# Four consecutive tokens in a partition, with the order of time restored by the copies of x and y

### What is the reference?

```python
# x: [8, 1024, 256], one layer of time mixing, one of channel mixing, one mixture of experts
def _time_mix(xn, Wr, Ww, Wk, Wv, Wo, time_decay):
    r = jax.nn.sigmoid(jnp.einsum('bsd,ed->bse', xn, Wr))
    w = -jnp.exp(jnp.einsum('bsd,ed->bse', xn, Ww))
    k = jnp.einsum('bsd,ed->bse', xn, Wk)
    v = jnp.einsum('bsd,ed->bse', xn, Wv)
    ewk = jnp.exp(w + k)
    decay = jnp.exp(time_decay)
    def step(carry, inp):                       # a scan over the 1024 tokens of a sequence
        num, den = carry
        e, vt = inp
        num = decay * num + e * vt
        den = decay * den + e
        return ((num, den), num / (den + WKV_EPS))
    ...
    return jnp.einsum('bsd,ed->bse', r * wkv, Wo), final_state

def _channel_mix(xn, Wkey, Wval, Wrec):
    k = jnp.square(jax.nn.relu(jnp.einsum('bsd,fd->bsf', xn, Wkey)))     # 1024 wide
    return jax.nn.sigmoid(jnp.einsum('bsd,ed->bse', xn, Wrec)) * jnp.einsum('bsf,df->bsd', k, Wval)

def _L0_ffn_ref(x, expert_sel, keys, values):
    gates = jax.nn.sigmoid(jnp.einsum('nd,ed->ne', xt, expert_sel))
    sel_val, sel_idx = jax.lax.top_k(gates, 4)                           # 4 of 32 experts
    gate_full = jnp.zeros_like(gates).at[jnp.arange(N)[:, None], sel_idx].set(sel_val)
    scores = jax.nn.relu(jnp.einsum('nd,edf->nef', xt, keys)) * gate_full[:, :, None]
    return jnp.einsum('nef,efv->nv', scores, values).reshape(B, S, -1)

h = _layernorm(x)                               # then, inside: h + time_mix(LN(h)), + channel_mix(LN(.))
x = x + _L0_attn_ref(h, ...)
x = x + _L0_ffn_ref(_layernorm(x), expert_sel, keys, values)
```

### What was edited?

Partition p of a tile of 512 tokens now holds the tokens 4p to 4p+3, where it held p, p+128, p+256 and p+384. One row of a transfer becomes 4 KB for x, residual and resid (1 KB before), 8 KB for the expert rows (4 KB before) and 2 KB for the output (1 KB before). The transposes still give the columns by group, so the ScalarE and VectorE copies of x out of PSUM read with a step of 128 elements and write in the order of time; those of y read in the order of time and write with that step. The routing's output row numbers are worked out anew in the setup (five small operations in place of one copy). Sizes, sums and the number of instructions elsewhere stay.

```diff
--- before.py
+++ after.py
@@ -79,6 +79,16 @@
     if isinstance(count, int) and count <= 0:
         return
     eng.wait_ge(sem, count)
+
+
+def in_time(columns):
+
+    return columns.rearrange("c (p j) -> c p j", j=J)
+
+
+def by_group(columns):
+
+    return columns.rearrange("c (j p) -> c p j", j=J)
 
 
 def program(nc, x, w_time, w_out, w_rec, w_key, w_val, ln_params, decay_in, sel_in, expert_in,
@@ -232,9 +242,11 @@
     slot_f = sb("slot_f", [P, J * TOPK])
     slot = sb("slot", [P, 2, J * TOPK], U32)
     out_row = sb("out_row", [P, J, TOPK])
+    row_step = sem("row_step")
     expert = sb("expert", [P, J, TOPK])
     full_before = sb("full_before", [P, E])
     shift = sb("shift", [P, E])
+    row_shift = shift[:, 0:1]
     full_from = sb("full_from", [P, E])
     over = ksq[:, 3, 0:J * E].rearrange("p (j e) -> p j e", j=J)
 
@@ -342,7 +354,7 @@
         @block.sync
         def _(sp):
 
-            sp.dma_start(x_sb[:, 0], x[0:TILE, :].rearrange("(j p) d -> p j d", p=P)).then_inc(x_loaded[0], 16)
+            sp.dma_start(x_sb[:, 0], x[0:TILE, :].rearrange("(p j) d -> p j d", p=P)).then_inc(x_loaded[0], 16)
             for name, to, source in (("decay", decay[:], "decay_in"), ("ln", ln[:], "ln_params"),
                                      ("t", raw_t[:], "w_time"), ("consts", consts[:], "consts_in"),
                                      ("o", raw_o[:], "w_out"), ("k", raw_k[:], "w_key"),
@@ -361,11 +373,11 @@
 
                     after(sp, xx_ready, t)
                     sp.dma_start(x_sb[:, 1 - p], x[bass.ds((t + 1) * TILE, TILE), :]
-                                 .rearrange("(j p) d -> p j d", p=P)).then_inc(x_loaded[1 - p], 16)
+                                 .rearrange("(p j) d -> p j d", p=P)).then_inc(x_loaded[1 - p], 16)
                 if has_v:
                     after(sp, x1_ready, t - 1)
                     sp.dma_start(residual[bass.ds((t - 2) * TILE, TILE), :]
-                                 .rearrange("(j p) d -> p j d", p=P), xp[:, p]).then_inc(x1_stored[p], 16)
+                                 .rearrange("(p j) d -> p j d", p=P), xp[:, p]).then_inc(x1_stored[p], 16)
 
                 if isinstance(t, int) and t == NT:
 
@@ -604,7 +616,8 @@
             def hi1(tile):
                 for k in range(KD):
                     act.wait_ge(t1_ready, 2 * tile + k + 1)
-                    act.activation(xn1t_hi[:, k, :], ps[:, TR + k, :], ACT.Copy).then_inc(hi1_ready, 1)
+                    act.activation(in_time(xn1t_hi[:, k, :]), by_group(ps[:, TR + k, :]), ACT.Copy
+                                   ).then_inc(hi1_ready, 1)
 
             def ln_apply(n, dst, src, tile, ready):
 
@@ -727,7 +740,8 @@
                 if has_t:
                     for m in range(KD):
                         act.wait_ge(yprod_ready, 2 * t + m + 1)
-                        act.activation(y_hi[:, m, :], th_r[:, m, :], ACT.Copy).then_inc(yhi_ready, 1)
+                        act.activation(by_group(y_hi[:, m, :]), in_time(th_r[:, m, :]), ACT.Copy
+                                       ).then_inc(yhi_ready, 1)
                 square(6)
                 square(7)
 
@@ -769,7 +783,8 @@
             def lo1(tile):
                 for k in range(KD):
                     dve.wait_ge(hi1_ready, 2 * tile + k + 1)
-                    dve.tensor_tensor(xn1t_lo[:, k, :], ps[:, TR + k, :], xn1t_hi[:, k, :].bitcast(F32),
+                    dve.tensor_tensor(in_time(xn1t_lo[:, k, :]), by_group(ps[:, TR + k, :]),
+                                      in_time(xn1t_hi[:, k, :].bitcast(F32)),
                                       ALU.subtract).then_inc(xn1t_ready, 1)
 
             def split(hi, lo, raw, n):
@@ -824,10 +839,16 @@
                     dve.wait_ge(loaded["consts"], 16)
                     dve.tensor_copy(tri_bf[:], consts[:, C_TRI:C_TRI + P])
                     dve.tensor_copy(list_end[:], consts[:, C_LIST:C_LIST + E])
-                    dve.tensor_copy(out_row[:], consts[:, C_OUTROW:C_OUTROW + J * TOPK]
-                                    .rearrange("p (j k) -> p j k", j=J))
 
                     split(wo_hi, wo_lo, raw_o, 1)
+
+                    dve.tensor_scalar(row_shift[:], consts[:, C_OUTROW:C_OUTROW + 1], -float(SPACED), float(J - 1),
+                                      ALU.add, ALU.mult).then_inc(row_step, 1)
+                    dve.wait_ge(row_step, 1)
+                    for j in range(J):
+                        ins = dve.tensor_scalar(out_row[:, j, :], consts[:, C_OUTROW + j * TOPK:C_OUTROW + (j + 1) * TOPK],
+                                                row_shift[:], float(j * TOPK * (P - 1)), ALU.add, ALU.subtract)
+                    ins.then_inc(row_step, 1)
                 def x1_sum():
 
                     dve.wait_ge(xx_ready, V + 1)
@@ -920,7 +941,8 @@
                     if has_t:
                         for m in range(KD):
                             dve.wait_ge(yhi_ready, 2 * t + m + 1)
-                            dve.tensor_tensor(y_lo[:, m, :], th_r[:, m, :], y_hi[:, m, :].bitcast(F32),
+                            dve.tensor_tensor(by_group(y_lo[:, m, :]), in_time(th_r[:, m, :]),
+                                              by_group(y_hi[:, m, :].bitcast(F32)),
                                               ALU.subtract).then_inc(y_ready, 1)
 
                 for m in range(KD):
@@ -1328,8 +1350,9 @@
             sp.wait_ge(y_done, NSTEPS)
             for n in range(RESID_PIECES):
                 groups = slice(n * RESID_PIECE, (n + 1) * RESID_PIECE)
-                sp.dma_start(resid[:, groups, :], residual[n * RESID_PIECE * P:(n + 1) * RESID_PIECE * P, :]
-                             .rearrange("(g p) d -> p g d", p=P)).then_inc(resid_loaded[n > 0], 16)
+                sp.dma_start(resid[:, groups, :].rearrange("p (t j) d -> p t j d", j=J),
+                             residual[n * RESID_PIECE * P:(n + 1) * RESID_PIECE * P, :]
+                             .rearrange("(t p j) d -> p t j d", p=P, j=J)).then_inc(resid_loaded[n > 0], 16)
 
         @block.tensor
         def _(pe):
@@ -1469,6 +1492,15 @@
     sum_step = sem("sum_step")
     ADDS = TOPK * GROUPS
     assert DEPTH * GROUPS == RESID_PIECE
+    HALVES = J // GROUPS
+
+    def tile_of(r, ring):
+
+        return ring * (DEPTH // HALVES) + r // HALVES
+
+    def of_tile(r):
+
+        return slice(r % HALVES * GROUPS, (r % HALVES + 1) * GROUPS)
 
     with nc.Block() as block:
         def loop(eng, step):
@@ -1482,10 +1514,9 @@
         @block.sync
         def _(sp):
             def step(i, r, ring):
-                tokens = GROUPS * P
                 after(sp, sum_step, ADDS * (i - DEPTH + 1))
-                sp.dma_start(ye[:, r], expert_rows[bass.ds(i * (tokens * TOPK), tokens * TOPK), :]
-                             .rearrange("(g p k) d -> p g k d", p=P, k=TOPK)).then_inc(ye_loaded[r], 16)
+                sp.dma_start(ye[:, r], expert_rows[bass.ds(tile_of(r, ring) * (TILE * TOPK), TILE * TOPK), :]
+                             .rearrange("(p g k) d -> p g k d", p=P, k=TOPK)[:, of_tile(r)]).then_inc(ye_loaded[r], 16)
 
             loop(sp, step)
 
@@ -1512,7 +1543,8 @@
         def _(act):
             def step(i, r, ring):
                 act.wait_ge(sum_step, ADDS * (i + 1))
-                act.dma_start(out[bass.ds(i * (GROUPS * P), GROUPS * P), :].rearrange("(g p) d -> p g d", p=P),
+                act.dma_start(out[bass.ds(tile_of(r, ring) * TILE, TILE), :]
+                              .rearrange("(p g) d -> p g d", p=P)[:, of_tile(r)],
                               resid[:, bass.ds(i * GROUPS, GROUPS), :]).then_inc(stored, 16)
 
             loop(act, step)
```

### Where does the old version spend its time?

One profiled execution on the slowest core, in us unless ns is written; L12 is line 12 of the kernel. 1 busy time (PEld: TensorE's weight loads), 2 busy tenths in 40 slices (PEclk: granted clock), 3 DMA queues, 4 the chain that ended last, 5 costly groups with the idle time before them and its releaser, 6 DMA issues. The chain is left out here.

```text
span 1379.9 us, 30666 instructions
## 1 busy us (share of the span) xinstructions
PE 1136.2 (82%) x8007; PEld 1042.2 (76%) x8008; DVE 1018.8 (74%) x2346; ACT 800.2 (58%) x1489; POOL 821.0 (59%) x902
## 2 busy tenths in 40 slices
PE   7699999999999999999998922999999999990000
PEld 6588898889888988888887811999999999990000
DVE  4789888988898888889887574565656666650999
ACT  3468556855685666567655551677777777770000
POOL 1623666866676686668665574577777777772000
PEclk9799999999999999999999855899999999995555
DMA  6001121221222121212211836566666666649998
GB/s 217 0 16 32 62 70 56 78 72 52 76 73 73 46 84 61 79 44 86 69 59 51 322 126 176 157 201 194 196 189 197 192 192 192 198 140 306 412 413 329
DMA packets 119840, 192.81 MB, mean 140 GB/s; under 512 B 17378, under 2 KB 93420, under 8 KB 118384
## 3 DMA queue, kind: packets, MB, share of 16 engines
q1 hardware_dynamic: 82672, 114.03, 25.9%
q0 software_dynamic: 26112, 67.68, 13.4%
q10 hardware_dynamic: 11008, 10.52, 2.3%
HBM read 101.09 MB, written 95.26 MB: 142 GB/s over the span
## 5 line engine op out<-in xcount | busy, mean ns | idle before, releaser
L1451 POOL DMA_INDIRECT expert_rows<-y,dest x288 | 285.9, 993 | 120.9 <-issue 85.6
L1180 POOL DMA_INDIRECT lists<-rows,slot x256 | 293.3, 1146 | 74.8 <-issue 71.3
L1356 PE MATMUL ps<-xt_hi,keys 128*128 128x128 f32 x1152 | 226.1, 283 | 0.0
L1356 PEld LDWEIGHTS ps<-xt_hi,keys 128*128 128x128 f32 x1152 | 190.7, 196 | 0.0
L1427 DVE TENSOR_TENSOR xt_lo<-ps,xt_hi 128x512 fp32r<-128x512 f32 x144 | 99.6, 692 | 111.8 <-ACT xt_hi L1384 110.6
L1356 PE MATMUL ps<-xt_lo,keys 128*128 128x128 f32 x576 | 160.6, 279 | 0.0
L582 PE MATMUL ps<-wv_hi,k_hi 128*128 128x256 f32 x512 | 147.6, 288 | 2.0 <-DVE k_lo L892 2.0
L584 PE MATMUL ps<-wv_lo,k_hi 128*128 128x256 f32 x512 | 144.9, 283 | 0.0
L586 PE MATMUL ps<-wv_hi,k_lo 128*128 128x256 f32 x512 | 144.8, 283 | 0.0
L1504 DVE SCALAR_TENSOR_TENSOR resid<-ye,gates,resid 128x256 f32 (+1 forms) x256 | 101.7, 479 | 34.3 <-DMA ye<-expert_rows 33.8
L1396 ACT ACTIVATE y<-ps 128x512 f32<-128x512 f32 x144 | 86.1, 598 | 69.7 <-PE ps L1372 69.4
(11 more groups left out here) (202 smaller groups left out, 3412.3 us busy)
## 6 DMA issues: line engine op xcount, KB each, us to landing
xr<-lists SPq DMA_DIRECT2D x288, 130.0 KB
ye<-expert_rows SPq DMA_DIRECT2D x32, 1024.0 KB, 20.8
x_sb<-in_x SPq DMA_DIRECT2D x16, 512.0 KB, 3.8
residual<-xp SPq DMA_DIRECT2D x16, 512.0 KB, 4.6
experts_raw<-in_expert_in SPq DMA_DIRECT2D x8, 1024.0 KB, 16.6
resid<-residual SPq DMA_DIRECT2D x4, 2048.0 KB, 16.3
out_dram<-resid ACTq DMA_DIRECT2D x32, 256.0 KB, 8.4
expert_rows<-y,dest POOLq DMA_INDIRECT x288
```

The lines of the kernel that those rows point to most:

```text
L1180: pool.indirect_dma_start(lists, bass.IndirectOffsetOnAxis(ap=slot[:, q, n:n + 1], axis=0), rows[:, q, n // TOPK, :], None).then_inc(held_ ...
L1356: mm = pe.matmul(ps[:, H + q % HBANKS, c], keys[:, q, s, half, k * DE:(k + 1) * DE], m[:, q, k, c], start=n == 0, stop=n == 3 * KD - 1)
L1451: pool.indirect_dma_start(expert_rows, bass.IndirectOffsetOnAxis(ap=dest[:, r, s:s + 1], axis=0), y[:, r, s, :], None, bounds_check=OUT_RO ...
```

### How long did it take before?

| | |
|---|---|
| median of 3 runs | 1383.65 us (1377.24 to 1383.79) |
| the profiled execution | 1381.79 us, span 1379.9 us |
| granted clock of TensorE, mean | 0.911 |
| TensorE busy | 1136.2 us (82%) |
| VectorE busy | 1018.8 us (74%) |
| ScalarE busy | 800.2 us (58%) |
| GpSimd busy | 821.0 us (59%) |
| DMA packets | 119840, of which 93420 under 2 KB |

### What was predicted before the run?

TensorE, busy 48.7 of 51 us, was the tight engine in a tile; VectorE set the last stage's pace. 1383.65 - 4.2 + 0.5 = 1379.95 us, rounded to 1379.5 with a slightly faster first load of x; range 1371 to 1389.

### What happened to the run time?

The kernel needs nearly the same time, 0.47% more.

The changed kernel takes 1385.10 us (median of 28 runs, 1379.49 to 1391.53); the kernel before takes 1378.72 us in the same comparison (28 runs, 1373.58 to 1384.92). The ratio is 1.0047, 95% interval 1.0035 to 1.0059: the change makes the kernel 0.47% slower, about 6.4 us.

What follows compares the result with a forecast made beforehand.

Steps and rivals of the forecast that it cites:

- The hand-over to the last stage: Before the last stage's first addition, loading 9.44 MB at 413 instead of 348 GB/s was to save 4.2 us.
- The price of the step: In the first stage, stepped copies and subtractions of x and y were to take about 0.43 us more each.
- so the 1.7 us fit: Mixing tile: 1.7 us more on VectorE and ScalarE was to fit, as VectorE idles 2.39 us before xp.
- 0.5 us charged for leaks: First stage: added copy time reaching TensorE was to cost 0.5 us in all.
- The check made for y_lo: In one first-stage tile, y_lo is finished at 416.8 us and used at 421.5 us.
- The strongest way to slower: Steps across PSUM adding 2 us to each of VectorE's four operations: 2.8 us over in 16 tiles, about 1425 us.
- within 0.5%: Whole kernel: time within 0.5% of before, chance 0.53; faster by more 0.30, slower by more 0.17.

### Why was the prediction wrong?

**The main cause of the outcome.** The change makes the kernel 0.47% slower (interval 0.35 to 0.59%) because the copies that restore the order of y for the output product write SBUF in steps. With these two copies written contiguously, which leaves y in the order of time, and all else of the change kept, the kernel took 1373.25 us, 0.37% less than before; the stepped copies therefore cost about 11.6 us, and the rest of the change gives about 5 us. The larger part of the cost is indirect. In 6 of the first 13 routed tiles one of GpSimd's scatters to the lists takes 4.9 to 5.3 us instead of about 1, while VectorE runs six operations with two SBUF inputs; GpSimd's multiplication into chosen queues behind it, VectorE waits 4.4 us for that, and the next tile is 1.1 to 1.8 us late, 9.1 us in all. With the multiplication put before the last three scatters, and every stepped copy kept, the last tile came 9.1 us earlier and the kernel took 1378.82 us, 6.3 us less than the changed one, since 4.3 us were lost again behind the last tile. With the step on the side that is read, the copies were as long (1175 and 1095 ns against 1190 and 1094) but only one scatter took 3.0 us and none more, and the kernel took 1377.18 us. What the longer copies cost beside the held scatters is 2.5 us (11.6 less 9.1) or 4 us (1377.18 against 1373.25), and no trace shows where.

**The hand-over to the last stage: right, 0.9 us over.** Forecast was that only the load of resid before the first addition can shrink, from 348 to 413 GB/s, for 4.2 us. Measured were 412 GB/s and 3.3 us from the first load of resid to the first addition (29.7 to 26.4 us); VectorE's 256 additions stayed at 102 us. In the six other kernels with the longer rows the same stretch took 26.3 to 27.0 us.

**The price of the step: about right for y, wrong for x.** Forecast were 0.43 us on each of eight operations per tile, taken from one reduction that reads in steps. The copies of x, reading PSUM in steps of 512 bytes, cost nothing (612 ns after 610, 676 after 684). The copies of y, writing SBUF, cost 0.54 us on ScalarE and 0.40 us on VectorE each. Per tile this is 1.07 and 0.81 us, less than the 1.7 us that were forecast for each engine. The Trainium skill (SBUF — State Buffer, the note on cachelines under "Door 1: The DMA port swizzle") says that consecutive accesses in SBUF keep full bandwidth while they hit the same line of 16 bytes, four fp32 values, and that each access that crosses to a new line pays a penalty. The traces agree: steps of 16 bytes (read) and of 512 bytes (written) both cost 0.40 to 0.54 us. The same note warns of any non-contiguous access to PSUM in matmuls; for ScalarE and VectorE reading PSUM the traces here show no cost.

**The step that failed: "so the 1.7 us fit", and 0.5 us charged for leaks.** It compared the 1.7 us added on VectorE and on ScalarE with VectorE's idle time, 6.9 us of a stretch of 51 us (a tile takes 46.7 us, with 6.8 us idle), and took the 2.39 us that xp waited for TensorE as the slack. Neither speaks of the third engine. GpSimd was not in the sum at all, since the change gives it no work; it lost 4 us in a tile all the same, and the loss went past the 2.4 us of slack to TensorE. The last tile came 9.9 us later, 9.1 us of it from the held scatters, where 0.5 us were charged. TensorE, which in a tile of before waited 0.5 us at most for the next transposes, waited 1.5 to 2.1 us in each tile with a held scatter. What could have been read beforehand is that slot_f already waited for chosen in each of those 13 tiles (21.9 us, each up to 1.9 us), so GpSimd's end of the tile lay within 2.4 us of the path, behind eight scatters that share a stretch with VectorE. That one of them would be held was in no row of before. The check made for y_lo, finished at 416.8 us and used at 421.5 us (TensorE's first product with y_lo starts at 421.75 us; 421.5 us is that with y_hi), was sound and looked at the wrong place.

**The strongest way to slower: named, but for another reason.** It feared steps across PSUM that cost 2 us more on each of VectorE's four operations, and gave 1425 us. Those steps cost nothing, and only two of the four read PSUM. The measured 1385.10 us lie inside the range of 1371 to 1389 us, and 0.47% inside the "within 0.5%" that was held most likely; both are luck, for the forecast was faster by 0.3% and the kernel came out slower. The sum also started from 1383.65 us, the median of three runs, 4.9 us above the 1378.72 us of 28: from there it gives about 1374.6 us, 10.5 us too little.

**How the block comes about: in part open.** The length of the hold is shown: with y_lo short the scatter takes 4.27 us, with y_lo long 5.09 us, and both times it ends 0.9 us behind the start of the next VectorE operation that has only one SBUF input, about the 0.96 us that an undisturbed scatter takes. Of the 22 scatters of 3 us or more in all traces 20 end so. That the copy of y_hi has to do with whether a scatter is caught is shown too, by one trace each: y_hi alone in steps gives seven held scatters in 13 tiles, y_lo alone in steps none, although VectorE's run is then 4.3 us long. It is not the rows that are routed: y is out of its order in these two kernels, and in the right order one kernel has six held scatters and another hardly one.

What it is about the copy is not settled. A later end, which would shift the engines against each other, is not enough: with the step on the side that is read the copy ends as late, and one scatter takes 3.0 us. With the same copy made contiguously in four pieces the kernel took 1377.81 us, as with steps (1378.14), but its trace holds one such scatter only. That leaves the write in steps as the likelier cause in most tiles, argued and not shown; the traces have one more sign for it. In the three kernels that write y_hi in steps, VectorE's reduction to mask, which runs beside that copy just before the six operations, takes 1.18 to 1.25 us in all 19 tiles whose 13th scatter is held and 1.03 to 1.11 us in the other 20 (1.04 to 1.14 us in all tiles of the other five traces, 1.12 us where the pieces have their held scatter):

```profile
418.68 1.10 DVE L1024 TENSOR_REDUCE mask<-chosen 128x128 bf16<-128x512 f32 x1
465.46 1.20 DVE L1024 TENSOR_REDUCE mask<-chosen 128x128 bf16<-128x512 f32 x1
```

(The changed kernel, a tile without and the next one with a held scatter.) So something differs already before the scatter begins; why it does in some tiles and not in others no run shows. In the trace of before the same run of operations lies beside the same scatters and holds none of them. The Trainium skill (SBUF — State Buffer, Who interferes with whom) says that a VectorE instruction with two SBUF inputs contends with a GpSimd instruction that reads SBUF, that the lock between the two is exclusive, and that the order in which they issue decides which of them is blocked. The traces agree that the scatter is held by such instructions; they differ in that it is held across up to six of them on end, and mostly not at all.

### What carries over to other kernels?

Price an operation that gets longer not only against the idle time of its own engine, but also against the engine whose work shares the stretch with it: ask which queue on GpSimd stands beside a run of VectorE operations with two SBUF inputs, and what waits behind that queue. If something on the path waits for the last operation of such a queue, put it before the last scatters, as the early multiplication did for 9.1 us of the tiles, and look at what then waits behind it (4.3 us here). When an order has to be restored by a copy, do it where the data is read from PSUM; a step on SBUF, read or written, cost 0.40 to 0.54 us for 512 columns. Here that was not to be had for y: of the kernels that give every token its own y none was faster than the one before, clear of noise (step on the side that is read 0.9993, interval 0.9981 to 1.0006; early multiplication 1.0001).

### What was not expected of the hardware?

- A read of PSUM with a step of 512 bytes is free on ScalarE and VectorE (612 and 676 ns for 128x512, without a step 610 and 684 ns). In SBUF a step costs the same read (16 bytes: 1175 and 1095 ns) as written (512 bytes: 1190 and 1094 ns).
- A scatter issued by GpSimd, 0.96 us alone, can be held through six VectorE operations on end (5.09 us), and is in most cases (20 of 22) let go only at the first one that has a single input in SBUF.
- The same instructions hold a scatter in one tile and none in the next: of 13 tiles 7 have one over 3 us with y_hi alone in steps, none with each copy of y contiguous in one operation, and one with y_hi copied contiguously in four.
- TensorE's granted clock fell from 1.00 to 0.50 for some 3 us behind a wait of 2.0 us in three of eight traces, and stayed at 1.00 behind the same wait in the other five; a fall made the tile 1.3 to 1.4 us longer.
